# Reordering three places of a one-core transformer block kernel: a query projection before a weight-chain product, a transpose group behind that chain, and the second projection half before the up-weight transposes

## The diff under test

In `fill[0]` the query projection QP of sequence 1 goes ahead of the second SELB. The transposes DTR now wait for both SELB products and not for the first alone, and the wait for both that stood at the first UB is gone. In `fill[3]` the second half of the projections of sequence 1 (KP, QP, STK) goes ahead of the four UT steps, so that UT and the XL behind it come later.

```diff
-               [("XT", 1, 0), ("CT", 1, 0), ("KP", 1, 0), ("SELB", LOW - 1, 1),
-                ("SELB", LOW - 1, 0), ("QP", 1, 0), ("STK", 1, 0), ("CM", 0, 0), ("KA", 1, 0)])
+               [("XT", 1, 0), ("CT", 1, 0), ("KP", 1, 0), ("SELB", LOW - 1, 1), ("QP", 1, 0),
+                ("SELB", LOW - 1, 0), ("STK", 1, 0), ("CM", 0, 0), ("KA", 1, 0)])
...
-    fill[3] = (steps("UT", 0, 4) + [("XL", 2, 0), ("XL", 3, 0), ("KP", 1, 1), ("QP", 1, 1), ("STK", 1, 1), ("CM", 1, 0), ("VM", 1, 0)] +
+    fill[3] = ([("KP", 1, 1), ("QP", 1, 1), ("STK", 1, 1)] + steps("UT", 0, 4) + [("XL", 2, 0), ("XL", 3, 0), ("CM", 1, 0), ("VM", 1, 0)] +
                [("LX", 2, 0), ("LX", 3, 0), ("LV", 2, 0), ("XN", 2, 0)])
...
                 elif name == "DTR":
-                    pe.wait_ge(chain_ready, 1)
+                    pe.wait_ge(chain_ready, 2)
...
                     if i == 0:
                         pe.wait_ge(wexpT_ready, 1)
-                        pe.wait_ge(chain_ready, 2)
```

## The computation

```python
def _L0_xattn_ref(query, key, value, key_padding_mask, Wq, bq, Wk, bk, Wv, bv, Wo, bo):
    q = (query @ Wq.T + bq).reshape(bsz, tgt_len, 16, 16).transpose(0, 2, 1, 3)
    k = (key @ Wk.T + bk).reshape(bsz, src_len, 16, 16).transpose(0, 2, 1, 3)
    v = (value @ Wv.T + bv).reshape(bsz, src_len, 16, 16).transpose(0, 2, 1, 3)
    scores = jnp.einsum('bhtd,bhsd->bhts', q, k) * 16 ** (-0.5)
    scores = jnp.where(causal_mask[None, None], neg_inf, scores)
    scores = jnp.where(key_padding_mask[:, None, None, :], neg_inf, scores)
    attn = jax.nn.softmax(scores, axis=-1)
    out = jnp.einsum('bhts,bhsd->bhtd', attn, v).transpose(0, 2, 1, 3).reshape(bsz, tgt_len, 256)
    return out @ Wo.T + bo

def _L0_ffn_ref(x, W_exp, b_exp, up_weights, up_bias, down_weights, W_con, b_con, down_bias):
    h = jnp.einsum('bsd,dh->bsh', x, W_exp) + b_exp        # 256 -> 1024
    h = butterfly(h, up_weights, 1024)                     # ten stages
    h = jax.nn.gelu(h + up_bias, approximate=False)
    h = butterfly(h, down_weights, 1024)
    return jnp.einsum('bsh,hd->bsd', h, W_con) + b_con + down_bias

x = x + jnp.tanh(g_xattn[0]) * _L0_xattn_ref(_layernorm(x), ctx_1024, ctx_1024, mask, ...)
x = x + jnp.tanh(g_ffn[0]) * _L0_ffn_ref(_layernorm(x), ...)
```

## The kernel as it stood

| what | before |
|---|---|
| time, median of 3 runs (lowest to highest) | 462.64 us (460.44 to 466.56) |
| profiled execution: its time, its span | 462.64 us, 460.9 us |
| mean granted TensorE clock | 0.926 |
| TensorE matmul busy | 390.8 us, 85% of the span |
| VectorE busy | 288.1 us, 63% |
| ScalarE busy | 204.9 us, 44% |
| GpSimd busy | 190.2 us, 41% |
| chain that ended last | TensorE 58%, VectorE 21%, ScalarE 8%, DMA 4% |
| load of x of one sequence, issue to landing | 4.8 us (median of 4) |

### Its profile

One profiled execution on the slowest core, in us unless ns is written; L12 is line 12 of the kernel. 1 busy time (PEld: TensorE's weight loads), 2 busy tenths in 40 slices (PEclk: granted clock), 3 DMA queues, 4 the chain that ended last, 5 costly groups with the idle time before them and its releaser, 6 DMA issues.

```text
span 460.9 us, 6568 instructions
## 1 busy us (share of the span) xinstructions
PE 390.8 (85%) x2030; PEld 224.2 (49%) x2031; DVE 288.1 (63%) x980; ACT 204.9 (44%) x346; POOL 190.2 (41%) x320
## 2 busy tenths in 40 slices
PE   7588898786898797698999798889999779789897
PEld 3363534453354454354467464335675333457456
DVE  5768978779987879765362789653738923015001
ACT  4330415269262643275633453665334466622420
POOL 8789333568975586143121134441212512211100
PEclk9787799797597899899999999999999899899999
DMA  8934695910138209275100076910000000000001
GB/s 269 179 112 133 90 187 119 125 39 1 31 110 113 29 4 133 50 90 58 39 20 18 13 93 93 119 22 0 25 26 2 0 3 1 1 23 8 18 4 41
DMA packets 30431, 28.13 MB, mean 61 GB/s; under 512 B 6706, under 2 KB 29688, under 8 KB 30268
## 3 DMA queue, kind: packets, MB, share of 16 engines
q1 hardware_dynamic: 29084, 26.60, 33.1%
q0 software_dynamic: 768, 0.59, 0.6%
q10 hardware_dynamic: 544, 0.52, 0.4%
HBM read 12.62 MB, written 2.10 MB: 32 GB/s over the span
## 4 chain that ended last, share of the span: by engine, by line
PE 58%; DVE 21%; ACT 8%; issue 4%; DMA 4%; SPq 2%; POOL 2%; ACTq 0%; DVEq 0%; POOLq 0%
PE ps_misc L1296 13%; PE ps_misc L1306 12%; PE ps_oacc L1269 6%; DVE ps_sm L947 5%; PE ps_st L1249 5%; PE ps_misc L1119 5%; PE ps_sm L1225 5%; PE ps_misc L1077 4%; PE ps_misc L1286 3%; PE ps_misc L1182 3%; DMA stack<-qp 2%; ACT probs L791 2%; DVE rest L896 2%; ACT L791 2%; SPq L536 2%
## 5 line engine op out<-in xcount | busy, mean ns | idle before, releaser
L947 DVE CUSTOM_DVE_ANT_0 ps_sm<-ps_sm,tri 128x384 f32<-128x384 f32 (+3 forms) x256 | 120.1, 513 | 48.5 <-PE ps_sm L1225 47.3
L675 POOL TENSOR_SCALAR_AFFINE_SELECT probs<-probs 128x256 f32<-128x256 f32 (+1 forms) x160 | 60.1, 380 | 209.2 <-ACT probs L791 206.0
L791 ACT ACTIVATE probs<-ps_st 128x512 f32<-128x512 f32 x160 | 89.6, 597 | 70.1 <-PE ps_st L1249 69.1
L1225 PE MATMUL ps_sm<-stack 97*128 97x384 bf16 (+3 forms) x256 | 64.8, 319 | 9.9 <-DVE rowmax L947 9.2
L1249 PE MATMUL ps_st<-stack 100*128 100x512 bf16 (+3 forms) x256 | 60.5, 317 | 12.1 <-ACT probs L791 11.2
L1296 PE MATMUL ps_misc<-xnT,Wu 128*128 128x512 f32 x128 | 58.3, 601 | 4.3 <-ACT hT L808 3.4
L1306 PE MATMUL ps_misc<-Wd,hT 128*128 128x256 f32 x256 | 57.9, 382 | 0.8 <-ACT hT L808 0.8
L1306 PEld LDWEIGHTS ps_misc<-Wd,hT 128*128 128x128 f32 x256 | 47.9, 190 | 9.7 <-ACT hT L808 1.7
L1269 PE MATMUL ps_oacc<-probs,Vs 128*32 128x256 f32 (+3 forms) x512 | 47.4, 467 | 1.1 <-POOL probs L675 0.9
L1225 PEld LDWEIGHTS ps_sm<-stack 97*128 97x128 bf16 x256 | 23.9, 102 | 49.3 <-DVE rowmax L947 22.4
L1013 DVE TENSOR_TENSOR ob<-ps_misc,X 128x256 f32<-128x256 f32 x16 | 6.8, 424 | 62.3 <-PE ps_misc L1306 62.3
(11 more groups left out here) (153 smaller groups left out, 586.9 us busy)
## 6 DMA issues: line engine op xcount, KB each, us to landing
stack<-kp SPq DMA_DIRECT2D x42, 128.0 KB
stack<-qp SPq DMA_DIRECT2D x42, 128.0 KB
ctxA<-in_ctx_dram SPq DMA_DIRECT2D x8, 512.0 KB, 5.5
X<-in_x_dram SPq DMA_DIRECT2D x4, 512.0 KB, 4.8
out_dram<-ob SPq DMA_DIRECT2D x16, 128.0 KB, 1.7
Wu<-in_L_ffn_W_exp_dram SPq DMA_DIRECT2D x1, 1024.0 KB, 8.5
Wd<-in_L_ffn_W_con_dram SPq DMA_DIRECT2D x1, 1024.0 KB, 10.3
stack<-kp SPq DMA_DIRECT2D x12, 64.0 KB, 2.9
```

What stands on the lines that cost most here:

```text
L675: pool.affine_select(out=v, in_=v, compare_op=ALU.is_ge, fill=0.0, base=0, pattern=[[0, nblk], [1, P]], channel_multiplier=-1).then_inc(ma ...
L791: act.activation(probs[:, T * (n % P_RING):T * (n % P_RING) + T], ST[n % ST_RING][:, :], ACT.Exp, scale=SCALE).then_inc(exp_done, 1)
L947: ins = dve.tensor_tensor_reduce(out=SM[n % SM_RING][:, at:at + w], in0=SM[n % SM_RING][:, at:at + w], in1=tri[:, T - w:T], scale=1.0, sca ...
L1225: ins = pe.matmul(SM[n % SM_RING][:, at:at + w], Qs[b % 2][0:KROWS + 1, hh, P * qt:P * qt + P], Ks[b % 2][0:KROWS + 1, hh, 0:w], start=Tru ...
```

## On the chip

Change in run time: +0.82%.

The changed kernel takes 467.26 us (median of 20 runs, 465.39 to 471.54) against 463.60 us (median of 20, 460.29 to 466.56) for the kernel before. The ratio is 1.0082, 95% interval 1.0057 to 1.0107: 0.8% slower, clear of noise, and no change by the 2% measure.

What follows compares the result with a forecast made beforehand. With the same work reordered, only stalls at two places could matter: TensorE bound by VectorE ending slot 0, and the load of x in slot 3. Sum: 462.6 + 1 + 1 = 464.6 us; predicted 464.5, range 460 to 469.

Steps and rivals of the forecast that it cites:

- Forecast for slot 0: End of slot 0: DTR, now needing the second SELB behind QP on VectorE, starts about 1.1 us later, partly recovered; +1 us.
- the term of +1: End of slot 0: the +1 us put on the later start of DTR.
- Forecast for slot 3: Slot 3: load of x starts near 140 to 141 us, lands at 145 to 148, about when LX wants it; +1 us.
- the two named stalls: TensorE's wait at the end of slot 0 and slot 3's load of x before LX: only these can move the time.
- an exposed microsecond of the load counts in full: Slot 3: exposed load time adds fully, as ScalarE already sits at LV 8.19 us and can do no exponential; within the +1.
- the earlier projections gain nothing: Slot 3: moving the two projections early gains nothing, since their readers are a slot away; no gain counted.
- The way to slower that was named: Slot 3: stack copies delay the load of x some 7 us, and DTR costs 2 us: about 472 us; slower chance 0.06.

## Review

### Why the prediction was right in size and short by a term

The main cause of the measured outcome: in the new slot 3 two paths to the statistics of x (the VectorE step LX) became longer at the same time. From the slot's first row-maxima scores to LX it took 19.5 us before and 22.2 us after. One path is TensorE waiting for two shared PSUM banks that VectorE, busy with the key and query projections, drains late (waits of 1.1 and 2.3 us, none of that kind in the old order); by it alone LX would have come 1.3 us later in the changed kernel's profile, and came 2.2 us later in a run where LX waited for no load. The other is the load of x. It is issued 11.3 us later, behind the twelve copies to the operand buffer, and landed 22.2 us behind those scores, when LX had started 19.5 us behind them before. Taking the load's wait away alone gained nothing that can be measured (ratio 1.0076 against 1.0082, 21.7 us from the scores to LX); giving the steps a third bank alone left the new order 0.6% behind the old, with the load then waited for by 3.13 us (22.6 us); with both, it was 19.5 us, as in the old order (19.5 with two banks, 19.9 with three).

- Forecast 464.5 us, range 460 to 469, no change by 2%; measured 467.26 us. The direction and the place of the larger part were right, the rise was about twice the forecast one (3.7 against 2).
- Forecast for slot 0: the transposes DTR start about 1.1 us later, and a part may come back; +1. The mechanism held. They start 1.3 us later, and 0.33 us of it is left 6 us on, since VectorE has less work behind them. By the trace the term of +1 was too large; the time can't decide it, since with this part alone the ratio is 1.0019 (0.9987 to 1.0051), and +1 us is 1.002.
- Forecast for slot 3: the load of x starts near 140 to 141 us and lands 4.8 us later, at 145 to 148, about when LX wants it; +1. It started at 143.73 and landed at 148.8 us, and LX waited 1.33 us. The term was right in size, partly by luck. The load started later than forecast because the UT steps (transposes of the up weights, whose room it takes) were held up. And the 4.8 us were too short for a load that stands behind the copies: it took 5.1 us, and with three banks, where it did start at 141.56 us, it took 6.8 us and LX waited 3.13 us.
- The step that failed: only the two named stalls were let move the time, and LX was taken as ready at the same time as before. No term stood for the two shared banks. The projections KP and QP are drained by VectorE, and so are the row maxima and the normalization; UT is drained by ScalarE. The old order spread VectorE's drains over the slot, the new one puts them together, and TensorE stood idle for 3.4 us at two of these banks. VectorE was free for LX 1.32 us later by it, and with the load's 1.33 us the slot was 2.65 us longer in the profile instead of the 1 us forecast. The Trainium skill, page Perfetto Trace Analysis, section Optimizing Tensor Performance, says that independent matmul groups should rotate through different PSUM banks so that the evacuation of one overlaps with the matmuls of the next. The trace agrees: the waits of 1.1 and 2.3 us are absent with three banks.
- Forecast: an exposed microsecond of the load counts in full. Not here: the 1.33 us ran beside the bank waits, and without it nothing measurable was gained. Where the load really was alone it did count: with UT split around the projections LX waited 10.96 us and the kernel was 3.0% slower.
- Forecast: the earlier projections gain nothing, as their readers are a slot away. Nothing was gained. But the readers are nearer than that: with the copies moved behind the load, TensorE waited 4.3 us for them and the kernel was 1.75% slower.
- The way to slower that was named, copies that hold the load up by some 7 us, is real in kind and smaller: with three banks, where the load is issued sooner behind the copies, it took 6.8 to 7.6 us to land against 3.5 to 4.8 in the kernel before. The copies moved 121 to 122 GB/s in the changed kernel, and the rate rose to 332 only when they were through, at 147 us. The Trainium skill, page DMA: Bandwidth & Descriptors, section Two DMAs through the same engine are not ordered, says that within one queue of one DMA engine the descriptors start in order; these landings fit that.

### What to carry to other kernels

When steps share a small ring of banks and each engine works in order, moving a step moves the drain of its neighbours too: list for each step that uses the ring which engine drains it, and look for runs of steps drained by the engine that is already full. When a wait newly shows on the critical chain, ask what second path ends just before it; here the test of each cause alone showed little, and only the run without both settled it. A load that has to wait for a late transpose must not stand behind bulk copies either: here it landed when the copies were through, whether it was issued 15.8 or 18.0 us into the slot.

### What the runs showed of the hardware that was not expected

- A stall of TensorE can cost more than its length. After the waits of 1.1 and 2.3 us, in the runs with the slot 3 part alone and with the load's wait removed, the granted clock from 136 to 144 us was 0.60 and 0.58 (near the lower of the two levels, 1.2 GHz), against 1.00 in the kernel before; eight value products took 1.94 us there and 1.07 us in the kernel before, and TensorE came to the last scores ahead of LX 20.7 to 20.8 us behind the first, against 19.7 in the changed kernel's profile. There the clock fell later (0.79), and that is its fastest run, which may be why it shows 2.6 us of the 3.7. But the kernel before had its own low clock in this slot, later: 0.53 and 0.50 from 144 to 150 us, after TensorE had waited 0.9 and 1.3 us. Over the whole profile the mean granted clock was no lower after the change (0.937 against 0.926), so no share of the 0.8% is shown to be the clock's.
- Issuing the copies is itself a block: six of them hold SyncE's queue for 3.8 to 3.9 us, about 0.64 us each. With UT split around the projections, twelve copies and the waits for their data put a 512 KB load 8 us back.
- Trading one bank of the row-maxima scores for a third shared bank made the old order 0.9% faster (ratio 0.9906, 0.9872 to 0.9940), though the scores then waited for VectorE up to 1.8 us at a time.
